# Convolution band matrices stored once for both rows of a pair (spatial) or both halves (temporal), and loaded by two transfers each

### Which function is being tuned?

```python
# layer 0: depthwise convolutions with gates, in space and in time
for l, k in enumerate([k_t0, k_t1]):               # temporal
    ctx_t = gelu(dwconv1d(ctx_t, k))
    ctx_all_t = ctx_all_t + ctx_t * gates_t[..., l:l + 1]
...
for l, k in enumerate([k_sp0, k_sp1]):             # spatial
    ctx = gelu(dwconv2d(ctx, k))
    ctx_all = ctx_all + ctx * gates[..., l:l + 1]
...
x = x + (q * mod * mod_t) @ w_proj + b_proj
t = t + ffn0(ln_t(t))
# layer 1: one depthwise 5x5 convolution as a gate
conv = depthwise_5x5(ln_c(x), kernel)
x = x + (conv * alpha + bias) * ln_c(x) + ln_c(x)
t = t + ffn1(ln_t(t))
```

### What does the change do?

The matrix rows of the second spatial row (or the second temporal half) are those of the first, shifted by 56 (or 64) elements. The DRAM copy now holds one row per column position (or per position of a half), longer by that shift, and each load is made of two transfers that start at different columns of the same rows. Building has 3 instead of 5 spatial transfers per part, and all loads in the loops are doubled in number, with half the rows each. Waits count 32 instead of 16 per load.

```diff
-    band_t = nc.dram_tensor("band_t", (C, TP, TROW), F32).ap()
-    band_s = [nc.dram_tensor(f"band_s{i}", (C, POS, KC), F32).ap() for i in range(3)]
+    band_t = nc.dram_tensor("band_t", (C, TP // 2, TROW + TP // 2), F32).ap()
+    band_s = [nc.dram_tensor(f"band_s{i}", (C, W, KC + W), F32).ap() for i in range(3)]
...
-                n = TP // 4
-                src = bass.AP(tensor=strip_t.tensor, offset=GROUP * q * TSTRIP + TP - 1 - n * part,
-                              ap=[[TSTRIP, GROUP], [-1, n], [1, TROW]])
+                n = TP // 8
+                src = bass.AP(tensor=strip_t.tensor, offset=GROUP * q * TSTRIP + TP // 2 - 1 - n * part,
+                              ap=[[TSTRIP, GROUP], [-1, n], [1, TROW + TP // 2]])
...
-            def band_s_part(i, done, lo, n, r):
+            def band_s_part(i, done, q, side):
 
-                for w, count, strip in [(w, 1, EDGES[w]) for w in EDGES] + [(2, W - 4, INNER)]:
-                    src = bass.AP(tensor=strip_s.tensor, offset=((3 * lo + i) * STRIPS + strip) * STRIP + POS - 1 - W * r - w,
-                                  ap=[[3 * STRIPS * STRIP, n], [-1, count], [1, KC]])
-                    sp.dma_start(band_s[i][lo:lo + n, W * r + w:W * r + w + count, :], src).then_inc(done, 16)
+                lo, mid = GROUP * q, W // 2
+                edges = [(w, 1, EDGES[w]) for w in EDGES if w // mid == side]
+                for w, count, strip in edges + [((mid, mid - 2, INNER) if side else (2, mid - 2, INNER))]:
+                    src = bass.AP(tensor=strip_s.tensor, offset=((3 * lo + i) * STRIPS + strip) * STRIP + W - 1 - w,
+                                  ap=[[3 * STRIPS * STRIP, GROUP], [-1, count], [1, KC + W]])
+                    sp.dma_start(band_s[i][lo:lo + GROUP, w:w + count, :], src).then_inc(done, 16)
...
+            def load_t(dst, k, done):
+
+                for a in range(2):
+                    at = TP // 2 * (1 - a)
+                    sp.dma_start(dst[TP // 2 * a:TP // 2 * (a + 1)], band_t[k, :, at:at + TROW]).then_inc(done, 16)
+
+            def load_s(dst, i, k, done):
+
+                for r in range(2):
+                    at = W * (1 - r)
+                    sp.dma_start(dst[W * r:W * (r + 1)], band_s[i][k, :, at:at + KC]).then_inc(done, 16)
...
-                        sp.dma_start(b_w0[:, j, :], band_s[0][k + 4]).then_inc(b_w0_in[j], 16)
+                        load_s(b_w0[:, j, :], 0, k + 4, b_w0_in[j])
...
-                        sp.dma_start(b_wt[:, j], band_t[k + 4]).then_inc(b_wt_in[j], 16)
-                        sp.dma_start(b_w1[:, j, :], band_s[1][k + 4]).then_inc(b_w1_in[j], 16)
+                        load_t(b_wt[:, j], k + 4, b_wt_in[j])
+                        load_s(b_w1[:, j, :], 1, k + 4, b_w1_in[j])
...
-                        sp.dma_start(b_w0[:, j, :], band_s[2][k + 4]).then_inc(g_w_in[j], 16)
+                        load_s(b_w0[:, j, :], 2, k + 4, g_w_in[j])
```

More of the change, by code:

```diff
@@ L408, in band_part @@
             def band_part(part):
-                q, i, r = part // 4, part // 2 % 2, part % 2
+                q, i, side = part // 4, part // 2 % 2, part % 2
                 band_t_part(q, part % 4)
-                band_s_part(i, s_band[q], GROUP * q, GROUP, r)
+                band_s_part(i, s_band[q], q, side)
+            def load_t(dst, k, done):
+                for a in range(2):
+                    at = TP // 2 * (1 - a)
+                    sp.dma_start(dst[TP // 2 * a:TP // 2 * (a + 1)], band_t[k, :, at:at + TROW]).then_inc(done, 16)
@@ L450, in video @@
                     for q in range(C // GROUP):
-                        sp.wait_ge(s_band[q], 16 * 24)
+                        sp.wait_ge(s_band[q], 16 * 16)
                 def phase_b(k, j, live):
@@ L473, in turn @@
                     if first and 0 <= k - 2 < 12:
-                        band_s_part(2, s_band1, GROUP * ((k - 2) // 2), GROUP, k % 2)
+                        band_s_part(2, s_band1, (k - 2) // 2, k % 2)
                 turns2(v, 8, 8, turn)
                 after_rows2(sp, v)
-                sp.wait_ge(s_band1, 16 * 60)
+                sp.wait_ge(s_band1, 16 * 36)
                 def phase_g(k, j, live):
@@ L676, in phase_b @@
                         b, w = (j + 3) % DEEP, (j + 1) % 2
-                        pe.wait_ge(b_wt_in[b], START + 4 * C * v + 4 * (k + 3 - b) + 16)
+                        pe.wait_ge(b_wt_in[b], START + 8 * C * v + 8 * (k + 3 - b) + 32)
                         pe.wait_ge(b_tx_in, START + n + 4)
@@ L681, in phase_b @@
                                          start=True, stop=True).then_inc(b_t1, 1)
-                        pe.wait_ge(b_w0_in[b], START + 4 * C * v + 4 * (k + 3 - b) + 16)
+                        pe.wait_ge(b_w0_in[b], START + 8 * C * v + 8 * (k + 3 - b) + 32)
                         pe.wait_ge(b_sx_in, START + n + 4)
@@ L690, in phase_b @@
                         nc.tensor.matmul(ps[:, 2, 0:NT], b_wt[:, b, TPITCH:TROW], g1t[:, u, :], start=True, stop=True).then_inc(b_t2, 1)
-                        pe.wait_ge(b_w1_in[b], START + 4 * C * v + 4 * (k + 2 - b) + 16)
+                        pe.wait_ge(b_w1_in[b], START + 8 * C * v + 8 * (k + 2 - b) + 32)
                         pe.wait_ge(b_g1s, START + n + 3)
@@ L716, in phase_g @@
                         b = (j + 2) % DEEP
-                        pe.wait_ge(g_w_in[b], START + 4 * C * v + 4 * (k + 2 - b) + 16)
+                        pe.wait_ge(g_w_in[b], START + 8 * C * v + 8 * (k + 2 - b) + 32)
                         pe.wait_ge(g_x_in, START + n + 3)
```

### What did one profiled run look like?

One profiled execution on the slowest core, in us unless ns is written; L12 is line 12 of the kernel. 1 busy time (PEld: TensorE's weight loads), 2 busy tenths in 40 slices (PEclk: granted clock), 3 DMA queues, 4 the chain that ended last, 5 costly groups with the idle time before them and its releaser, 6 DMA issues.

```text
span 4641.0 us, 103001 instructions
## 1 busy us (share of the span) xinstructions
PE 4188.4 (90%) x28284; PEld 3645.4 (79%) x28284; DVE 3536.6 (76%) x8868; ACT 3145.4 (68%) x6238; POOL 2294.2 (49%) x2466
## 2 busy tenths in 40 slices
PE   5999999988889999988788999998888899999877
PEld 4879987776767998778667899776866799877765
DVE  2336659978987666997898666798799766699788
ACT  2337758855667776884666777786476677688468
POOL 2225545555444553555544455355554455355555
PEclk9999999988879999999887999998998899999877
DMA  8834436223334442214233444222333344322322
GB/s 235 242 110 137 139 111 189 68 76 88 81 81 119 139 139 82 67 52 117 74 84 79 135 139 121 73 69 56 108 86 86 103 139 139 97 69 65 89 63 57
DMA packets 594263, 487.99 MB, mean 105 GB/s; under 512 B 349001, under 2 KB 572362, under 8 KB 593866
## 3 DMA queue, kind: packets, MB, share of 16 engines
q1 hardware_dynamic: 593962, 484.17, 37.7%
HBM read 404.21 MB, written 137.31 MB: 117 GB/s over the span
## 4 chain that ended last, share of the span: by engine, by line
PE 56%; DVE 31%; issue 6%; POOL 3%; DMA 1%; ACT 1%; SPq 0%; DVEq 0%; POOLq 0%; ACTq 0%
PE ps L669 28%; DVE f_h L963 10%; DVE stats L299 7%; PE ps L551 5%; DVE spat L977 5%; PE ps L544 4%; PE ps L680 3%; PE ps L690 3%; PE ps L701 3%; DVE f_y L973 2%; DVE c_prod L997 2%; DVE spat L1007 2%; PE ps L559 2%; PE ps L519 2%; PE ps L527 1%
## 5 line engine op out<-in xcount | busy, mean ns | idle before, releaser
L669 PE MATMUL ps<-b_sx,b_w 112*112 112x216 f32 (+1 forms) x4608 | 931.8, 352 | 39.9 <-DMA b_w<-band_s 39.9
L669 PEld LDWEIGHTS ps<-b_sx,b_w 112*112 112x112 f32 x4608 | 820.7, 179 | 79.3 <-issue 41.8
L754 ACT ACTIVATE f_h<-ps 128x1344 f16<-128x1344 f32 x448 | 577.5, 1289 | 184.3 <-PE ps L519 174.1
L963 DVE TENSOR_SCALAR f_h<-f_h,b1q 128x448 f16<-128x448 f16 x1344 | 643.5, 532 | 7.5 <-ACT f_h L754 7.4
L317 POOL TENSOR_TENSOR f_xn<-spat,stats 112x768 f32<-112x768 f32 x224 | 353.0, 1576 | 598.0 <-PE ps L512 504.5
L1187 POOL TENSOR_TENSOR p2t<-g2t,second 128x196 f32<-128x196 f32 x384 | 231.0, 602 | 575.6 <-ACT g2t L875 575.1
L669 PE MATMUL ps<-g1s,b_w 112*112 112x216 f32 (+1 forms) x2304 | 488.7, 348 | 0.0
L1064 DVE TENSOR_REDUCE second<-ps 112x224 f32 (+1 forms) x384 | 150.1, 391 | 430.1 <-ACT ps L877 430.1
L759 ACT ACTIVATE f_h<-f_h 128x1344 fp8e5<-128x1344 f16 x336 | 442.8, 1318 | 43.5 <-DVE f_h L963 43.5
L527 PEld LDWEIGHTS ps<-w2q,f_h 128*112 128x112 fp8e5 x5376 | 391.9, 151 | 67.1 <-issue 40.9
L527 PE MATMUL ps<-w2q,f_h 128*112 128x96 fp8e5 x5376 | 406.2, 233 | 37.4 <-ACT f_y L764 30.0
(11 more groups left out here) (102 smaller groups left out, 9793.5 us busy)
## 6 DMA issues: line engine op xcount, KB each, us to landing
b_w<-band_s SPq DMA_DIRECT2D x1152, 147.0 KB, 2.2
b_wt<-band_t SPq DMA_DIRECT2D x384, 144.0 KB, 2.2
band_s<-strip_s SPq DMA_DIRECT2D x36, 1092.0 KB, 7.5
a_x<-in_x_dram SPq DMA_DIRECT2D x112, 336.0 KB, 3.2
q_scratch<-second SPq DMA_DIRECT2D x112, 336.0 KB, 3.0
second<-q_scratch SPq DMA_DIRECT2D x112, 336.0 KB, 3.2
c_x<-in_x_dram SPq DMA_DIRECT2D x224, 168.0 KB, 2.5
out_dram<-spat SPq DMA_DIRECT2D x112, 336.0 KB, 3.9
```

What stands on the lines that cost most here:

```text
L669: mm = nc.tensor.matmul(o[:, :, lo:hi], w[:, POS * (1 - off):POS * (2 - off)], rhs(lo + off, hi + off), start=(i == 0), stop=(i == 2))
L754: nc.scalar.activation(f_h16[:, h], ps[:, 0:HB, 0:HALF], ACT.Copy).then_inc(sF[l].h16, 1)
L963: op = nc.vector.tensor_scalar(f_h16[:, h, m, :], f_h16[:, h, m, :], b1q[l][:, m:m + 1], 0.0, ALU.add, ALU.max)
```

### What were the times without the change?

| what | value |
|---|---|
| median of three runs | 4637.72 us (4636.8 to 4641.29) |
| profiled execution, its own time | 4642.83 us |
| span in the profile | 4641.0 us |
| TensorE matmul busy | 4188.4 us (90%) |
| VectorE busy | 3536.6 us (76%) |
| mean granted TensorE clock | 0.922 |
| share of the chain that ended last on TensorE | 56% |
| HBM read and written | 404.21 MB, 137.31 MB |

### Faster or slower?

The edit cost 3.4% of the run time.

| | before | after |
|---|---|---|
| median | 4639.51 us | 4799.37 us |
| span in the profile | 4641.0 us | 4804.7 us |
| HBM read, written | 404.21, 137.31 MB | 380.64, 113.74 MB |
| first row stage | 344.3 us | 340.8 us |
| first convolution stages (layer 0), four videos | 1240.3 us | 1383.1 us |

The changed kernel takes 1.0338 times the time of before, 95% interval 1.0307 to 1.0368: slower by about 160 us. (The median of before now includes a fourth run, beside the changed kernel.) The stage lengths are worked out from the traces, from the first to the last matmul with a spatial band in a stage; 142.8 + 25.3 us lost in the two kinds of convolution stage, 4.1 us won over all first row stages, and small remainders of the others make up the 163.7 us between the spans.

What follows compares the result with a forecast made beforehand. The prediction took TensorE to bound every stage the change touches. From 4637.7 us it took 3.3 us for the first load of x and added 3.9 us for stage openings: 4638.3 us, predicted as 4638 us, range 4626 to 4656.

Steps and rivals of the forecast that it cites:

- the first load of x: First row stage: this load, queued behind the first building part, gains about 3.3 us, 2.1 from queueing and 1.2 from issues.
- less queueing: First load of x: 5.5 us is queueing, of which the smaller first building part removes 0.39, or 2.1 us.
- Six issues of the first convolution stage: First convolution stage: SyncE's six issues take about 2.1 us of a channel's 3.25 us, so the steady loop should not move.
- the loop over four buffers: Last convolution: loop matmul, issue, landing, matmul takes some 3.8 us with the second issue, inside the 4.4 us four buffers allow.
- The openings of the stages: Eight convolution stages await first weights: temporal 0.65 us later, last stage's 0.32 us; 4 x 0.97 = 3.9 us lost.
- The strongest way to a slower kernel: Last convolution: split loads landing near 3.9 us make 1.28 instead of 1.09 us a channel, about 4708 us; slower: 0.20.

### Why was the prediction wrong?

The change made the kernel slower, 4799.37 us against 4639.51 us, where no difference was forecast (4638 us). The main cause: the change doubles the number of transfers that SyncE issues in the channel loops, and SyncE then needs more time per channel than TensorE. In the first convolution stage six issues take 3.45 us with their arithmetic (2.45 us of issues, 1.00 us between them), and 3.56 us on average with the loop's branch once in four channels (371 issues in 220 us), where TensorE needs 3.22 us. This stage grew from 1240.3 to 1383.1 us in its four passes, 142.8 of the 163.7 us between the two spans. In the 220 us from 420 to 640 us SyncE waited 108.7 us for TensorE before, and not at all after. With only the loads split and the DRAM copy left as before, the kernel took 4809.41 us, so splitting the loads is enough for the whole loss; with the new row pitch and one transfer per load it took 4645.18 us beside 4641.59 us, so the rows' new layout costs nothing.

The number of issues is not all of it. The issues of the two temporal halves, and of the spatial half behind them, are dearer than those of before. An estimate: at the prices of before (0.352 us temporal, 0.380 us for the one behind it, 0.32 us for each of the other three) the six would take 2.04 us instead of 2.45 us, and a channel about 3.15 us instead of 3.56 us, just under TensorE's 3.22 us. By this estimate the loss of the first convolution stage needs the doubled number and the dearer issues together; no run separates the two.

Point by point:

- **Building is not on the path, but for the first load of x, which was to bring 3.3 us.** Right in the mechanism, and too small by a quarter. The load fell from 8.67 to 5.41 us, 3.3 us where 2.1 us of less queueing were forecast, and was issued 1.16 us earlier, where 1.2 us were forecast. (The first part of the building is 1,038 KB, one transfer of 637, one of 352 and two of 24.5, not 1,063 KB; that moves the forecast by 0.1 us.) The first transposes started 4.4 us earlier and the first row stage became 3.5 us shorter. The second row stages did not move (1319.0 and 1319.2 us), although 23.57 MB less was written to HBM.
- **Six issues of the first convolution stage take about 2.1 us of a channel's 3.25 us, so its loop does not move.** This is the step that failed, by the price of SyncE's turn. The six were priced at the bare duration of an issue, 0.317 to 0.38 us. Measured were 2.45 us for the issues, as a temporal half takes 0.47 to 0.49 us where the whole took 0.352 us, and the spatial issue behind the two halves 0.52 us instead of 0.38 us; and 1.00 us of moves, sums, waits' instructions and gaps, of which the prediction had nothing. The kernel before could have warned: from 420 to 640 us SyncE waited 108.7 of 220 us, so it was at work for 111.3 us in 68 channels, 1.64 us per channel. Double that, 3.27 us, is already at TensorE's 3.22 us. It counts the loop's branch twice and the dearer issues not at all, so it shows how little room there was, not the loss.
- **In the last convolution SyncE needs 0.7 of 1.09 us, and the loop over four buffers has 0.6 us to spare.** Wrong in the same term. Two issues with their arithmetic take about 1.03 us (1041.555 to 1042.584 in the trace) and the loop's branch another 0.45 us or so once in four channels. From 1020 to 1090 us there were 118 issues, so the eight of four channels take 4.75 us, where TensorE did four channels in 4.43 us before (24 of 380 records in 70.19 us). Before, SyncE waited 33.5 of these 70 us for TensorE, in 63 waits; after, it waited for nobody. The 36.5 us of work are 0.58 us per channel, and double that, 1.16 us, is over TensorE's 1.11 us. The loss was 25.3 us. With SyncE's loops unrolled eight times instead of four and no transfer changed, the kernel took 4759.7 us, and this stage fell from 462.4 to 443.4 us, as a bound SyncE would give. The first convolution fell from 1383.1 to 1362.5 us, of which a part can be the spread between passes of one program, up to 9.4 us each.
- **The openings of the stages cost some 0.65 us each for the temporal weights.** About right for the temporal weights: from the end of the last store to the first temporal matmul it took 3.4 us before (340.19 to 343.56) and 4.2 us after (335.76 to 340.0). The last convolution's stages were to open 0.32 us later each; the first of them did not, with 2.63 us from its first load to its first matmul before (981.21 to 983.84) and 2.52 us after (1008.22 to 1010.74). Both are small beside the loss.
- **The strongest way to a slower kernel was transfers that land late in the last convolution, for 70 us.** The side was the right one, the way was not. The temporal halves landed in a median of 2.1 us, where the whole had taken 2.2 us, and a spatial half that could be followed landed in 2.3 us; and most of the loss was in the other stage.

The loss has a threshold; it is not a price per transfer. With the change for the spatial bands alone, five issues per channel, the first convolution took 1242.6 us against 1240.3 us before, and SyncE still waited 0.64 us per channel for TensorE, so it worked for 2.58 us of 3.22 us. Splitting the temporal load as well, which is the sixth issue, takes it to 3.56 us: it makes the sum of the issues 2.45 instead of 1.70 us.

The Trainium skill, "Perfetto Trace Analysis", section "What "DMA-bound" means", names as one kind of DMA bound an issuing engine whose track is solid with DMA slices, which are the generation of descriptors and not the moving of data. The trace agrees in the kind of bound: after the change there were 371 issues in the 220 us from 420 to 640, with no wait of SyncE, at a DMA share of 0.46. It differs in that the track is not solid: the issues are 2.45 of 3.56 us, and the rest is SyncE's other instructions and gaps.

The Trainium skill, "DMA: Bandwidth & Descriptors", section "Issuing engines are not separate DMA queues", says that the sequencer's time to start a DMA is usually small relative to the DMA itself. Of one transfer that holds here (0.32 to 0.52 us against 2.1 us to landing), but the landings overlap and the issues do not, so it is the issues, with the arithmetic between them, that add up to 3.45 us per channel.

### What carries over to other kernels?

Before splitting a transfer in a steady loop, add up the issuing engine's time per turn from the kernel at hand: the turn less what that engine waits in it, which includes address arithmetic, waits and the loop's branch; in the kernel before, the listed durations of the issues were 1.05 of 1.64 us in one loop and 0.32 of 0.58 us in the other. Here the doubled sums, 3.27 and 1.16 us, were just over the 3.22 and 1.11 us of the engine that bounded the loop, and both loops became slower with the DMA engines half idle (0.46 and 0.47). A halved transfer need not be cheaper to issue, so the doubled sum can be too low. Fewer bytes in DRAM were worth 4.4 us here, at the one load that queued behind the building; elsewhere another engine bounded the stage that wrote them.

### What did the runs show of the hardware that was not expected?

- The issue of a transfer does not get shorter with half the rows. 56 rows of 1344 bytes take 0.320 us and 112 rows 0.317 us; 64 rows of 1152 bytes take 0.48 us where 128 rows took 0.352 us. The row pitch is not the reason: with dense rows the half takes 0.479 us, and whole transfers from rows at the wider pitch take 0.352 us. What makes it dearer stays open.
- An issue that follows the two temporal halves takes 0.51 to 0.52 us, the next one 0.33 us, with the same shape. The kernel before shows the same on a smaller scale: 0.380 us right behind a temporal load, 0.32 us elsewhere. The time of an issue here depends on what was issued just before it.
- With 122 issues of 56 rows from 1012 to 1088 us after the change go 1708 packets of 4 bytes, 14 per transfer; with 68 issues of 112 rows before go 1098, about 16 per transfer. The Trainium skill, "DMA: Bandwidth & Descriptors", section "Why a DMA increments its semaphore by 16 and not by 1", says that a transfer runs on the largest number of engines, at most 16, that divides the slowest dimension of both its sides, and that each of these engines ends with a write to the semaphore. That gives 14 for 56 rows and 16 for 112, and the counts agree. No cost of it shows: the two spatial halves that open the last convolution of the first video had landed 2.3 us after the first was issued (1008.22 to 1010.49), the whole before at the same place 2.4 us after its issue (981.21 to 983.59).
- The chain of waits can name the wrong engine by a small margin. In the last convolution after the change it gives nearly all to TensorE's matmuls, whose ends are modelled:

```profile
by line: PE ps L683 99.0%; issue 1.3%
```

Yet SyncE had no wait left there, and with its loop unrolled 19.0 of the 25.3 us came back.
